# Node stages of a graph network rewritten: narrower edge windows, channel-major sums, stores moved to SyncE

## The edit

Every 128 nodes get a window of their own, of 192 edges (96 partitions of two), instead of 384 edges for 256 nodes. The sums come out with channels on the partitions, so the transposes before the next product go. In layer 0 one product yields both the row to normalise and its product with centred W1. All `z` rows stay in SBUF (`z_res`), so layers 1 and 2 no longer read them back. There the bias enters the sums by one extra contraction row, scaled by the square root of the degree; the scale by degree is taken out of the PReLU, which is homogeneous. Loops are unrolled. In layer 0 SyncE stores the results; in layers 1 and 2 it stores the gathered rows, which GpSimd did. The path for unusual edge lists (`flag`) and the edge stage change only to fit.

```diff
 # layer 0, cut
+def first_layer(nc, sb, sem, pair, ctx, groups, chunks, ...):
+    WS, XS, OS = 3, 3, 3
+    win = sb("win", [XP, WS, HALF, XW, R])              # XP, XW = 96, 2
+    hot = sb("hot", [P, 2, HALF * XW, P])
...
     @block.sync
+        def loads(h):
+            s = h % WS
+            lows = [sp.value_load(lo_i[0:1, h * HALF + u:h * HALF + u + 1], ...) for u in range(HALF)]
+            if h >= WS:
+                sp.wait_ge(summed, h - WS + 1)
+            for u, low in enumerate(lows):
+                sp.dma_start(win[:, s, u], rows[bass.ds(low, SPAN), :].rearrange("(p w) c -> p w c", w=XW)).then_inc(win_in[s], 16)
+            x = h % XS
+            if h >= XS:
+                sp.wait_ge(y1, h - XS + 1)
+                sp.wait_ge(own_ps, h - XS + 1)
+            sp.dma_start(xc[0:C, x, :], a["xT"][0:C, h * COLS:(h + 1) * COLS]).then_inc(xc_in[x], 16)
+        def stores(h):
+            sp.wait_ge(x_set, HALF * (h + 1))
+            sp.dma_start(x1_tab[h * COLS:(h + 1) * COLS, :].rearrange("(t p) c -> p t c", p=P), x_rows[:, h % OS]).then_inc(x_out[h % OS], 16)
+            sp.wait_ge(z_low, 2 * (h + 1))
+            sp.wait_ge(z_high, 2 * (h + 1))
+            sp.dma_start(z_tab[h * COLS:(h + 1) * COLS, :].rearrange("(t p) c -> p t c", p=P),
+                         z_res[:, h * HALF:(h + 1) * HALF, :]).then_inc(z_out, 16)
+        for i in range(halves + 3):
+            if i < halves:
+                loads(i)
+            if 0 <= i - 3:
+                stores(i - 3)
     @block.vector
+        def hots(h):
+            dve.wait_ge(win_in[h % WS], 16 * HALF * (h // WS + 1))
+            if h >= 2:
+                dve.wait_ge(summed, h - 1)
+            V.scalar_tensor_tensor(hot[0:XP, h % 2], wide(win[...][:, :, DST], P), float(h * COLS), numbers[:], ...).then_inc(hot_set, 1)
+        def sums_and_x(h):                                # 97x512 from PSUM
+            dve.wait_ge(summed, h + 1)
...
+            V.scalar_tensor_tensor(y[0:C + 1, h % 2], ps_a[h % 2][0:C + 1, :], msx[:, 0:1], xc[:, h % XS, :], ALU.mult, ALU.add).then_inc(y1, 1)
+        def scales_of(h):                                 # five operations of 128x4
+            dve.wait_ge(roots, h + 1)
...
+            V.scalar_tensor_tensor(lift[:, s], mv[:, s, :, 0], -1.0, to_x[:, s], ALU.mult, ALU.mult).then_inc(lifted, 1)
+        def high_z(h):
+            for u in (2, 3):
+                V.tensor_scalar(z_res[:, h * HALF + u, :], of_tile(h, u)[:, C:2 * C], to_z[:, h % 2, u:u + 1], None, ALU.mult).then_inc(z_high, 1)
...
+        hots(0)
+        for i in range(halves + 2):
+            if i + 1 < halves:
+                hots(i + 1)
+            if i < halves:
+                sums_and_x(i)
+            if i >= 2:
+                scales_of(i - 2)
+            if i < halves:
+                add_own(i)
+            if i >= 2:
+                high_z(i - 2)
+            if 1 <= i <= halves:
+                statistics(i - 1)
+                moments(i - 1)
     @block.tensor
+        def products(h):
+            pe.wait_ge(y_set, h + 1)
+            if h >= 2:
+                pe.wait_ge(x_set, HALF * (h - 1))
...
+                last = T.matmul(of_tile(h, u), y[:, h % 2, u * P:(u + 1) * P], comb[:], start=True, stop=True)
+            last.then_inc(rows_set, 1)
+        for i in range(halves + 1):
+            if i < halves:
+                sum_edges(i)                              # 8 products of 128 columns
+                own_features(i)
+            if i >= 1:
+                products(i - 1)
     @block.scalar
+        def rows_out(h):
+            act.wait_ge(lifted, h + 1)
...
+            for u in (0, 1):
+                nc.scalar.activation(z_res[:, h * HALF + u, :], of_tile(h, u)[:, C:2 * C], ACT.Copy, scale=to_z[:, s, u:u + 1]).then_inc(z_low, 1)
+                x_row(u)                                  # Identity with bias lift, scale to_x, 128x96
+            act.wait_ge(z_high, 2 * (h + 1))
+            for u in (2, 3):
+                x_row(u)
+        for i in range(halves + 2):
+            if i < halves:
+                own_features(i)
+            if i >= 2:
+                rows_out(i - 2)
+            if 1 <= i <= halves:
+                square_roots(i - 1)
 # layers 1 and 2, cut
+def conv_layer(nc, sb, sem, pair, ctx, layer, groups, chunks, ...):
+    GS, WS, XS, OS = 3, 3, 3, 2
     @block.gpsimd
+        for g in range(groups):
+            if g >= GS:
+                pool.wait_ge(rows_in[g % GS], 16 * (g // GS))
+            for u in range(2 * HALF):
+                c = g * 2 * HALF + u
+                nc.gpsimd.indirect_dma_start(g_rows[:, g % GS, u, :], None, z_of,
+                                             bass.IndirectOffsetOnAxis(ends_i[:, 0, c:c + 1], axis=0)).then_inc(gathered[g % GS], 16)
     @block.sync
+        def store(g):
+            sp.wait_ge(gathered[g % GS], 16 * 2 * HALF * (g // GS + 1))
+            sp.dma_start(rows[g * 2 * COLS:(g + 1) * 2 * COLS, 0:C].rearrange("(u p) c -> p u c", p=P), g_rows[:, g % GS]).then_inc(rows_in[g % GS], 16)
+        for g in range(groups + 1):
+            if g < groups:
+                with sp.If(flag == 0):
+                    store(g)
+                sp.wait_ge(rows_in[g % GS], 16 * (g // GS + 1))
+            if g >= 1:
+                for k in range(2):
+                    loads(2 * (g - 1) + k)                # windows; in layer 2 also x1 rows
     @block.vector
+        def hots(h):                                      # once for each u and w: 96x128
+                    V.tensor_scalar(hot[0:XP, h % 2, u * XW + w, :], iota_i[0:XP, :], float((h * HALF + u) * P), win[0:XP, s, u, w, DST:DST + 1],
+                                    ALU.add, ALU.is_equal).then_inc(hot_set, 1)
...
     @block.tensor
+        def sum_edges(h):
+                T.matmul(to, z_res[:, h * HALF + u, :], ident[:], start=True, stop=False)
+                T.matmul(to, win[0:C + 1, h % WS, u, 0, 0:C], hot[0:C + 1, s, u * XW, :], start=False, stop=False)
+                last = T.matmul(to, win[0:XP, h % WS, u, 1, 0:C], hot[0:XP, s, u * XW + 1, :], start=False, stop=True)
...
+        def rows_back(h):                                 # layer 2; layer 1 has one product by w2
+                T.matmul(to, part[:, s, 0, u * P:(u + 1) * P], ident[0:C, 0:C], start=True, stop=False)
+                last = T.matmul(to, part[:, s, 1, u * P:(u + 1) * P], minus[:], start=False, stop=True)
...
```

More of the change, by code:

```diff
@@ L16 @@
 XP, XW = 96, 2
+SPAN = XP * XW
+AHEAD = 3 * COLS
 NEAR = 2
@@ L711, in messages @@
                         T.matmul(ps_s[:, 16:17], ones[:], bad[:, 0:1], start=True, stop=True).then_inc(p_bad, 1)
+                    if peeled(it) and it == 1 and s == 3:
+                        pe.wait_ge(steps, when["windows"])
+                        T.matmul(ps_s[0:C, 32:32 + C], centre[:], w1[:], start=True, stop=True).then_inc(p_w1, 1)
                 edge_sums(pe, messages, 1, looped=False)
@@ L793, in _ @@
                 act.wait_ge(stored, 16 * (groups + 3))
-        for layer in range(3):
+        with ExitStack() as c3:
+            z_res = c3.enter_context(nc.sbuf_tensor("z_res", [P, chunks, C], F32))
             with ExitStack() as c2:
-                node_layer(nc, maker(c2, f"l{layer}_"), *semaphores(c2, f"l{layer}_"), c2, layer, groups, chunks,
-                           a, out, rows, area, z_tab, x1_tab, bank, iota_f, part_f, ident, base, ends_i, lo_i,
-                           pool_sems.get(layer), flag_i, w_node, (w1, w2), rowp, dinv)
@@ L803, in before @@
[L803 to L810, removed]
+                first_layer(nc, maker(c2, "l0_"), *semaphores(c2, "l0_"), c2, groups, chunks, a, rows, area, z_tab[0], x1_tab, bank,
+                            iota_f, part_f, lo_i, flag_i, w_node, comb, msx, nsc, z_res, sqs, dinv)
@@ new lines, in build_program, with whole_sums @@
+            for layer in (1, 2):
+                with ExitStack() as c2:
+                    conv_layer(nc, maker(c2, f"l{layer}_"), *semaphores(c2, f"l{layer}_"), c2, layer, groups, chunks, a, out, rows, area,
+                               z_tab[layer - 1], z_tab[1] if layer == 1 else None, x1_tab, sq_tab, bank, iota_i, iota_f, part_f, ident,
+                               ends_i, lo_i, pool_sems[layer], flag_i, w2, z_res, sqs, dinv)
+def whole_sums(nc, sp, part, groups, chunks, area, rows, big, sums, pad_rows, big_in, big_acc, big_out):
+    with sp.Fori(0, chunks) as t:
+        with sp.Fori(0, groups) as k:
+            free = sp.snap(t * groups + k + 1)
+            at = sp.snap(k * (2 * COLS))
+            sp.wait_ge(big_acc, free)
+            sp.dma_start(big, rows[bass.ds(at, 2 * COLS), :].rearrange("(p u) c -> p u c", p=P)).then_inc(big_in, 16)
+        summed_all = sp.snap(t * groups + (groups + 1))
+        to = sp.snap(t * SPAN + area)
+        to_pad = sp.snap(t * SPAN + (area + P))
+        sp.wait_ge(big_acc, summed_all)
```

(222 more changed lines are left out.)

757 lines of the change are left out of this document (334 added, 423 removed).

## The computation

```python
# first network: message MLP per edge, summed per node, plus the node MLP
message = _mlp(concat([x[row], x[col], edge_feat]), W_msg, ...)     # relu, batch norm
agg = segment_sum(message, col, N)
x = _layernorm(x + agg + _mlp(x, W_node, ...))
# second network: two graph convolutions with self-loops, each followed by PReLU
def gcn_conv(x, src, dst, W, b):
    deg = segment_sum(ones, dst, N)
    norm = rsqrt(deg)[src] * rsqrt(deg)[dst]
    return segment_sum((x @ W)[src] * norm[:, None], dst, N) + b
h = prelu(gcn_conv(x, src, dst, W1, b1), a)
h = prelu(gcn_conv(h, src, dst, W2, b2), a)
x = _layernorm(x + h)
```

## The kernel as it stood

| Item | Value |
|---|---|
| Median of three runs | 2754.17 us |
| The profiled execution's own time / its span | 2749.21 us / 2747.5 us |
| Mean granted TensorE clock (share of full) | 0.876 |
| Busy: PE / DVE / ACT / POOL | 2248.8 / 1938.9 / 1187.5 / 1773.0 us |
| Median issue to landing in layer 0: `z` store / `x1` store / `xc` read, 192 KB each | 2.0 / 3.3 / 2.9 us |

### Profiler output for the unedited kernel

The page is one execution under the profiler, slowest core; times in us unless marked ns, Lnnn a source line. Parts: engine busy times, 40 slices in busy tenths (PEclk is TensorE's granted clock), DMA queues, the critical chain, the costliest instruction groups (busy, mean ns, idle before and its releaser), DMA issues. The chain is left out here.

```text
span 2747.5 us, 62726 instructions
## 1 busy us (share of the span) xinstructions
PE 2248.8 (82%) x15214; PEld 1974.3 (72%) x15214; DVE 1938.9 (71%) x5645; ACT 1187.5 (43%) x3630; POOL 1773.0 (65%) x1780
## 2 busy tenths in 40 slices
PE   8899999999939999999936888888882777777675
PEld 4588778778728988988926878778772666666564
DVE  8546555666679999999924555555552888888886
ACT  6323223323306666766632444344440444444444
POOL 7677757773015555555548888888826888888881
PEclk9899889999969999999968989899895787777887
DMA  2357656666424444545415666666643777777774
GB/s 63 102 147 166 154 138 159 158 152 145 119 59 148 149 148 149 153 148 153 138 56 159 178 176 176 178 180 174 177 137 94 203 207 203 197 204 199 202 204 124
DMA packets 444538, 424.09 MB, mean 154 GB/s; under 512 B 105617, under 2 KB 390065, under 8 KB 444422
## 3 DMA queue, kind: packets, MB, share of 16 engines
q1 hardware_dynamic: 234292, 224.26, 28.3%
q0 software_dynamic: 51872, 101.51, 15.9%
q10 hardware_dynamic: 158258, 96.93, 12.0%
HBM read 287.05 MB, written 135.43 MB: 154 GB/s over the span
## 5 line engine op out<-in xcount | busy, mean ns | idle before, releaser
L1246 PEld LDWEIGHTS bank<-l_win,l_hot 128*128 128x128 f32 x7056 | 955.4, 215 | 73.4 <-issue 38.5
L933 POOL DMA_INDIRECT l_g_rows<-z,l_idx x784 | 844.0, 1077 | 225.9 <-issue 217.6
L1246 PE MATMUL bank<-l_win,l_hot 128*128 128x96 f32 (+1 forms) x7056 | 942.4, 297 | 0.0
L1068 DVE SCALAR_TENSOR_TENSOR l_hot<-l_win,base,l_numbers 128x768 f32<-128x768 f32 x588 | 614.3, 1046 | 311.7 <-DMA l_win<-rows 311.4
L578 POOL DMA_INDIRECT msg<-in_x,ends_i x392 | 372.1, 949 | 124.4 <-issue 119.2
L1243 PE MATMUL bank<-l_zr,ident 128*128 128x384 f32 x392 | 210.5, 625 | 262.9 <-DVE l_hot L1068 259.3
L1298 ACT ACTIVATE l_acc<-bank,dinv 128x96 f32<-128x96 f32 x784 | 202.3, 340 | 350.5 <-PE bank L1246 350.5
L960 POOL TENSOR_TENSOR l_acc<-l_acc,rowp 128x384 f32<-128x384 f32 x98 | 125.5, 1280 | 323.3 <-ACT l_acc L1285 323.3
L1320 ACT ACTIVATE l_o_rows<-l_acc,l_lift,l_inv 128x96 f32<-128x96 f32 x784 | 302.0, 458 | 59.6 <-DVE l_lift L1107 59.3
L1243 PEld LDWEIGHTS bank<-l_zr,ident 128*128 128x128 f32 x392 | 71.2, 227 | 274.9 <-DVE l_hot L1068 259.4
L388 DVE COPY g_cols<-bank 96x512 f32<-96x512 f32 x98 | 67.3, 687 | 244.7 <-PE bank L689 231.3
(11 more groups left out here) (192 smaller groups left out, 3711.5 us busy)
## 6 DMA issues: line engine op xcount, KB each, us to landing
l_win<-rows SPq DMA_DIRECT2D x588, 147.0 KB
z<-l_z_out ACTq DMA_DIRECT2D x196, 192.0 KB, 2.0
rows<-l_g_rows POOLq DMA_DIRECT2D x98, 384.0 KB
l_zr<-z SPq DMA_DIRECT2D x196, 192.0 KB
shared<-in_x SPq DMA_DIRECT2D x294, 72.0 KB
rows<-msg ACTq DMA_DIRECT2D x49, 392.0 KB
xc<-in_xT SPq DMA_DIRECT2D x98, 192.0 KB
l_xc<-in_xT SPq DMA_DIRECT2D x98, 192.0 KB, 2.9
```

The lines of the kernel that those rows point to most:

```text
L933: nc.gpsimd.indirect_dma_start(g_rows[:, s, u, :], None, z_of, bass.IndirectOffsetOnAxis(idx[:, s, u:u + 1], axis=0),).then_inc(gathered[s ...
L1068: V.scalar_tensor_tensor(hot[:, s, j * WINDOW:(j + 1) * WINDOW].rearrange("p w t m -> p w (t m)"), wide(win[:, s, j, :, DST], 2 * P), base ...
L1246: last = T.matmul(ps_a[s % 2][:, u * width:(u + 1) * width], hot[:, s, u // 2 * WINDOW + w, u % 2, :], win[:, s, u // 2, w, 0:width], star ...
```

## Forecast, written ahead of the run

Layer 0 was taken to be bound by a serial round through SyncE's stores and reads, layers 1 and 2 by GpSimd's gathers: 2754 + 370 - 165, about 2950 us, with 2930 us likeliest, range 2700 to 3040 us.

## On the chip

Run time went up by 26.7%.

The kernel with the change takes 3486.64 us (median of four runs, 3478.75 to 3508.32) against 2755.42 us before: a ratio of 1.267, 95% interval 1.260 to 1.274. It is clearly slower. Ratios with an interval compare only executions in the faster of the two states that executions showed, so they differ a little from the quotient of the medians.

| Stage | Before, us | After, us | Difference |
|---|---|---|---|
| Edge stage | 801.8 | 799.2 | -2.6 |
| Layer 0 | 616.8 | 1158.4 | +541.6 |
| Layer 1 | 655.7 | 704.2 | +48.5 |
| Layer 2 | 673.2 | 815.1 | +141.9 |
| Span | 2747.5 | 3476.9 | +729.4 |

A forecast was written before the change was run, and what follows sets the result against it.

The forecast's parts named there:

- Direction: Whole kernel: slower by over 0.5% at chance 0.79, within 0.5% at 0.04, faster by over 0.5% at 0.17.
- The mechanism in layer 0: Layer 0: reads of half h+1 follow stores of half h-3, so a period holds the whole round, 9.7 us.
- The 370: Layer 0: the loss in us, from 950 us for 98 halves against 580 us.
- VectorE's own work: Layer 0: VectorE's work per half falls little, to about 5.5 us.
- Layers 1 and 2: GpSimd loses index copies and stores; 392 gathers take 537 us; layers at 570 and 600 us, some 165 us saved.
- The 30 us allowed for starts and ends: Layers 1 and 2: starts and tails of some 30 us each, on top of 537 us of gathers.
- TensorE's clock: Layer 0: TensorE, idle for half of the round, gets a lower clock, but its work is not on the round.
- The way to the other side: Layer 0: issues and landing overlap, round closes within VectorE's 5.6 us; layer 0 takes 550 us, kernel near 2550 us.

## Afterwards

### Why the prediction was right and wrong

The main cause of the measured slowdown is the serial round that the change made of SyncE's program. It put stores, which wait for other engines, between two reads that those engines need, and the reading of window offsets into the same round. With only that order changed (each store behind the next reads, each wait for gathered rows one group later) the kernel took 2689.61 us (one run) in place of 3486.64, with the same engines, transfers and packets. With only the offsets read ahead of the waits, and all transfers in the order of the change, it took 2994.34 us (one run). With the stores back on ScalarE and GpSimd it took 2591.84 us, less than the 2755 us before the change.

- **Direction: right.** The forecast was a slower kernel, likeliest 2930 us, range 2700 to 3040. The measured 3486.64 us lies far outside, and the loss of 731 us is some four times the 176 us that 2930 implied.
- **The mechanism in layer 0: right, a term missing.** The forecast said that the reads of half h+1 wait for the stores of half h-3, these for ScalarE, VectorE and the comparison of half h. The trace shows this round, turn by turn. Its size was forecast as 9.7 us; the traced one is 11.68 us and layer 0 lost 542 us, not 370. (The 370 were counted from 580 us, the rounds of layer 0 before the change alone; the stage took 617 us, so 9.7 us a half meant a loss of 334.) Comparison, addition and scales took 2.43 us (2.9 forecast), ScalarE 1.93 (2.5), landing 1.45 (2): all less than forecast. Six issues took 2.83 (2.3). What the sum left out is the reading of four window offsets into SyncE's registers between the z store and the first read, 3.04 us. With the offsets read ahead of the stores the gap fell to 0.20 us, the round to 9.02 us and the stage from 1158 to 918 us. The kernel before read offsets too, two for each half, but with reads issued four halves ahead VectorE did not wait for them in layer 0, where it was busy for 520 of 520 us; the timeline of issues on which the sum rested does not show them. VectorE's own work, forecast at 5.5 us a half, was 4.5 us (361.5 us for 81 halves in a stretch of 960 us); it was not the bound, so this did not show in the time.
- **Layers 1 and 2: wrong.** They were forecast at 570 and 600 us, a saving of 165 us, on the ground that GpSimd loses its stores and its chain of gathers bounds these layers. The gathers did get faster on the mean and would need 10.0 us a group. But the stores went to SyncE, and the forecast did not follow SyncE's order there as it had in layer 0. SyncE issues a store, waits for it to land (median 4.7 us in layer 1, 5.8 in layer 2), reads eight offsets, issues the reads, and only then the next store: in the median 13.6 us a group in layer 1, 15.8 in layer 2. GpSimd waited for its buffers, 160 of 600 us in layer 1 and 221 in layer 2, and the layers took 704 and 815 us. With the wait for each landing one group later they took 550 and 646 us; with only the offsets read ahead of that wait, 556 and 705. This step, that GpSimd's chain would still be the bound, failed; these layers came out 349 us over their forecast, twice the 172 us by which layer 0 did. The 30 us allowed for starts and ends were short as well in layer 2: even with the stores back on GpSimd, which then waited for no buffer, it took 644 us and not 600, and the last 106 us of it came after the last gather was issued.
- **TensorE's clock: right.** The forecast said that it would fall, but that TensorE's work is not on the round. In layer 0 the granted clock was 0.69 on the mean, between the levels 1.0 (2.4 GHz) and 0.5 (1.2 GHz), where it had been 1.00; TensorE was idle in each round until the comparison came (416 us in a stretch of 960), and the products of the window sums took 426 ns on the mean. With the stores back on their engines the same products ran at a clock of 0.99 and took 281 ns.
- **The way to the other side**, that issues and landing overlap so that the round closes within VectorE's own work and the kernel ends near 2550 us, did not occur: the round stayed closed, at 11.8 us. A time near that one is what the rest of the change allows, but by another way: 2592 us with the stores put back, and layer 0 at 534 us.

On offsets, the Trainium skill (DMA: Bandwidth & Descriptors, section on latency and other measured facts) gives about 600 ns as the floor of a `tensor_load`. This trace differs: the load alone lasts 268 ns at the median, and only the whole step from one offset to the next, 0.55 us, comes near that figure. The same page of the Trainium skill, in its rules for kernel authors, advises to issue a transfer early and to wait for its semaphore late, so that it overlaps with compute; this case agrees, for with the wait for each landing one group later layers 1 and 2 together took 1196 us in place of 1519.

### What to carry to other kernels

Before a transfer is moved to another queue, write down that queue's whole program for one turn: every wait, register read and issue, in order. A store waits for the end of the pipeline, and a read behind it in program order then starts no earlier, however many buffers there are; put the reads of the next turns first, and wait for a landing one turn after issuing it. Check each stage for itself, since the engine that lost the work need not be the one that the work now holds up.

### What the runs showed of the hardware that was not expected

Reading one offset from SBUF into a register of SyncE's takes a load (268 ns at the median), a register operation (about 150 ns) and small gaps, 0.55 us in quiet stretches; four took 3.04 us in the round of layer 0, where single loads lasted up to 591 ns. With 392 windows a stage this is, as an estimate, at least 216 us of SyncE's time (392 x 0.55), somewhat more than issuing the reads (98 x 1.88 = 184 us).

A gather took 949 ns on the mean in the kernel after against 1077 ns before, with the same idle of about 0.3 us between two. The medians, 944 and 952 ns, hardly differ: most gathers took as long as before, and some longer ones (up to 2054 ns) raised the mean before the change. The long comparisons of 128x768 that ran beside it before are replaced by ones of 96x128; that this is the reason that fewer gathers are slowed was not tested.
